# Query x key-weight products: all 16 batches in the prologue, read back from DRAM, in place of one batch at a time in the loop

**Trace summary.** One profiled execution on the slowest core, in us unless ns is written; L12 is line 12 of the kernel. 1 busy time (PEld: TensorE's weight loads), 2 busy tenths in 40 slices (PEclk: granted clock), 3 DMA queues, 4 the chain that ended last, 5 costly groups with the idle time before them and its releaser, 6 DMA issues. The chain is left out here.

```text
span 2101.0 us, 34809 instructions
## 1 busy us (share of the span) xinstructions
PE 1954.0 (93%) x11540; PEld 1745.0 (83%) x11540; DVE 1400.3 (67%) x3072; ACT 958.6 (46%) x1616; POOL 596.5 (28%) x652
## 2 busy tenths in 40 slices
PE   5899999999999999999999999999999968769998
PEld 5789898989898988888888888898988857648887
DVE  6676667767676767776767676767666437745555
ACT  4354545454545454454545453545454322225443
POOL 4050404141323223131415050504040047621110
PEclk9899999999999999999999999999999978869999
DMA  6101010101010101010000000000100130011100
GB/s 214 59 4 36 15 46 7 44 15 34 15 34 15 34 15 34 15 34 25 24 25 24 25 24 25 24 25 24 37 15 1 41 111 31 1 50 41 41 20 21
DMA packets 40874, 69.52 MB, mean 33 GB/s; under 512 B 4721, under 2 KB 26609, under 8 KB 40817
## 3 DMA queue, kind: packets, MB, share of 16 engines
q1 hardware_dynamic: 40816, 68.77, 10.8%
HBM read 58.27 MB, written 10.49 MB: 33 GB/s over the span
## 5 line engine op out<-in xcount | busy, mean ns | idle before, releaser
L218 PE MATMUL o_bank<-probT,val 128*128 128x512 f32 x2496 | 685.2, 410 | 7.6 <-DVE probT L786 5.0
L218 PE MATMUL s_bank<-keyT,qkT 128*128 128x416 f32 x3072 | 633.1, 355 | 0.0
L218 PEld LDWEIGHTS s_bank<-keyT,qkT 128*128 128x128 f32 x3072 | 570.5, 188 | 20.8
L218 PEld LDWEIGHTS o_bank<-probT,val 128*128 128x128 f32 x2496 | 438.6, 189 | 90.3 <-DVE probT L786 11.6
L745 ACT ACTIVATE prob<-prob,negmax 128x1665 f32<-128x1665 f32 x128 | 216.1, 1688 | 381.5 <-DVE negmax L813 381.5
L786 DVE TENSOR_TENSOR probT<-t_bank,probT 128x512 fp32r<-128x512 f32 x416 | 284.9, 688 | 151.8 <-ACT probT L725 144.5
L808 DVE CUSTOM_DVE_ANT_0 prob<-s_bank,bias 128x416 f32<-128x416 f32 x512 | 297.0, 587 | 102.2 <-PE s_bank L218 99.4
L725 ACT ACTIVATE probT<-t_bank 128x512 fp32r<-128x512 f32 x416 | 243.3, 592 | 250.0 <-PE t_bank L878 248.0
L878 PE MATMUL t_bank<-ident,prob 128*128 128x128 f32 x1664 | 253.3, 275 | 8.4 <-DVE probT L786 6.0
L878 PEld LDWEIGHTS t_bank<-ident,prob 128*128 128x128 f32 x1664 | 200.3, 141 | 46.5 <-DVE probT L786 13.4
L343 POOL TENSOR_TENSOR small<-stats 128x9 f32<-128x9 f32 (+1 forms) x32 | 7.0, 217 | 766.1 <-DVE stats L297 766.1
(11 more groups left out here) (196 smaller groups left out, 2139.6 us busy)
## 6 DMA issues: line engine op xcount, KB each, us to landing
stage<-in_ctx SPq DMA_DIRECT2D x48, 512.0 KB, 3.7
q_scratch<-qstage SPq DMA_DIRECT2D x4, 1024.0 KB, 4.5
y_scratch<-ystage SPq DMA_DIRECT2D x32, 128.0 KB, 1.7
yraw<-y_scratch SPq DMA_DIRECT2D x8, 512.0 KB, 3.8
stage<-in_w SPq DMA_DIRECT2D x4, 1024.0 KB, 5.4
w2raw<-in_w SPq DMA_DIRECT2D x4, 1024.0 KB, 5.6
q<-q_scratch SPq DMA_DIRECT2D x15, 256.0 KB, 2.7
mask<-in_mask SPq DMA_DIRECT2D x16, 200.1 KB, 3.2
```

The lines of the kernel that those rows point to most:

```text
L218: mm = pe.matmul(out, weights(a), moving(b), start=first and n == 0, stop=last and n == 2)
```

**Old kernel.**

- time, median of 3: 2098.61 us (2097.41 to 2104.21)
- the profiled execution: span: 2101.0 us
- TensorE busy, whole span: 93%
- TensorE / VectorE / ScalarE / GpSimd busy, 500 to 600 us: 97.48 / 69.74 / 49.35 / 27.99 us
- the same, 0 to 60 us: 31.94 / 39.13 / 28.39 / 22.97 us
- first scores of batch 0: at 61.84 us
- the query products of the prologue (192 matmuls): 24.2 us of TensorE
- DMA, whole span: 69.52 MB, mean 33 GB/s

**Computes.**

```python
xn = layer_norm(ctx, g1, b1)            # 16 x 1601 x 256
ln_lat = layer_norm(layernorm(x), g2, b2)   # 16 x 64 x 256
q = ln_lat @ Wq                         # 256 -> 16 heads x 64
k, v = split(concat([xn, ln_lat]) @ Wkv)
weight = softmax(where(mask, (q * s) @ (k * s).T, -max))
x = x + (weight @ v) @ Wout
```

**Change tried.** The prologue computes the query x key-weight products of all batches. For each of 8 head pairs, 2 halves of the batches and 2 halves of the model width, six matmuls with 64 rows and 512 columns each write two banks, one per head of the pair; the two heads stand on rows 0 to 63 and 64 to 127. ScalarE and VectorE copy one bank each into a ring of four buffers, and each buffer (512 KB) is stored to DRAM. The query products of the prologue go to 16 groups of 6 matmuls of 512 columns. In the loop event Q has no matmuls any more: the products of the next batch (1 MB) are loaded once the last event Q of the present one has split its part, and ScalarE and VectorE split them into `qkT` from SBUF. Event B and `qblk` are gone. In the prologue the centring of batch 0's rows goes from VectorE to GpSimd, and the low parts of the query and value weights change engine as well.

```diff
-    def q_block_high(self, act, n, queries):
-
-        for h in range(2):
-            s = slice(h * L, h * L + L)
-            act.activation(self.W["qblk"][s, :, 0, s], queries[s, :, :], ACT.Copy).then_inc(self.qblk_high, 1)
-
+    def load_q(self, sp, index):
+
+        sp.dma_start(self.qk32[:, :, :, :, :].rearrange("p a k h l -> p (a k h) l"),
+                     self.qk_scratch[:, :, index, :]).then_inc(self.q_in, 16)
...
-                         qstage[:, 4 * t:4 * t + 4, :, :].rearrange("p b a l -> p b (a l)")).then_inc(q_out, 16)
-        sp.wait_ge(q_out, 16 * 4)
+        for m in range(4 * PAIRS):
+            n, k = m // 2, m % 2
+            pair, half = n % PAIRS, n // PAIRS
+            sp.wait_ge(qk_even, m + 1)
+            sp.wait_ge(qk_odd, m + 1)
+            at = (2 * pair + k) * 2
+            sp.dma_start(F.qk_scratch[:, at:at + 2, 8 * half:8 * half + 8, :].rearrange("p h b l -> p h (b l)"),
+                         qk_stage[:, m % QK_RING, :, :]).then_inc(F.qk_out[m % QK_RING], 16)
+            if m == 2 * PAIRS + 2:
+                for s in range(QK_RING):
+                    sp.wait_ge(F.qk_out[s], 16 * (2 * PAIRS // QK_RING))
+                F.load_q(sp, 0)
...
+        def absorb(m):
+            act.wait_ge(qk_full, m + 1)
+            if m >= QK_RING:
+                act.wait_ge(F.qk_out[m % QK_RING], 16 * (m // QK_RING))
+            act.activation(qk_stage[:, m % QK_RING, 0, :], qk_bank[2 * (m % 3)][:, :], ACT.Copy).then_inc(qk_even, 1)
...
-                pair = 2 * (n % 4) + half
-                for k in range(KD):
-                    mm = split_pair(pe, bank[n % 4][:, half * 256:(half + 1) * 256],
-                                    lambda q: wq[:, k, q, pair * P:(pair + 1) * P],
-                                    lambda q: latT[:, k, q, t * 256:(t + 1) * 256], k == 0, k == KD - 1)
...
+                mm = pe.transpose(qk_bank[n][:, t * P:(t + 1) * P], x[:, 4 * half + t, k * P:(k + 1) * P], W["ident"][:, :])
+            mm.then_inc(lat_full, 1)
+        pe.wait_ge(wl_done, 1)
+
+        def gemm(n):
+            pair, half = n % PAIRS, n // PAIRS
+            s = slice(half * 512, half * 512 + 512)
+            pe.wait_ge(lat_low, 2 + 2 * half)
+            if n >= 2:
+                pe.wait_ge(gemm_low, n - 1)
+            for k in range(KD):
+                mm = split_pair(pe, q_bank[n % 2][:, :], lambda q: wq[:, k, q, pair * P:(pair + 1) * P],
+                                lambda q: latT[:, k, q, s], k == 0, k == KD - 1)
+            mm.then_inc(gemm_full, 1)
+
+        def absorb(m):
+
+            n, k = m // 2, m % 2
+            pair, half = n % PAIRS, n // PAIRS
+            s = slice(half * 512, half * 512 + 512)
+            pe.wait_ge(lat_low, 4)
+            pe.wait_ge(wl_done, 2)
+            pe.wait_ge(gemm_low, n + 1)
+            if m >= 3:
+                pe.wait_ge(qk_even, m - 2)
+                pe.wait_ge(qk_odd, m - 2)
+            for r, (a, b) in enumerate(HL3):
+                for h in range(2):
+                    rows = slice(h * L, h * L + L)
+                    mm = pe.matmul(qk_bank[2 * (m % 3) + h][:, :], wk[rows, pair, a, k * P:(k + 1) * P],
+                                   qT[rows, b, pair, s], start=r == 0, stop=r == 2)
+            mm.then_inc(qk_full, 1)
+        tiles(gemm, absorb, lambda n: None)
...
             wait(sp, mask_done, n, 2, 0)
-            wait(sp, qblk_done, n, 2, 0)
-            sp.dma_start(q32[:, :, :], F.q_scratch[index]).then_inc(q_in, 16)
+            wait(sp, q_done, n, 8, 0)
+            if n.turn is None and n.off == 1:
+
+                for s in range(QK_RING):
+                    sp.wait_ge(F.qk_out[s], 16 * (4 * PAIRS // QK_RING))
+            F.load_q(sp, index)
...
+                    i = e[1]
+                    wait(act, q_in, b, 16, 16)
+                    wait(act, score_out, b, 32, 4 * i - 4)
+                    act.activation(qkT[:, i % 2, :, 0, :], qk32[:, i, :, :, :].rearrange("p k h l -> p k (h l)"),
+                                   ACT.Copy).then_inc(q_high, 1)
                 if kind == "K":
...
+                    i = e[1]
+                    wait(dve, q_high, b, 8, i + 1)
+                    dve.tensor_tensor(qkT[:, i % 2, :, 1, :], qk32[:, i, :, :, :].rearrange("p k h l -> p k (h l)"),
+                                      qkT[:, i % 2, :, 0, :].bitcast(F32), ALU.subtract).then_inc(q_done, 1)
...
                     mm.then_inc(t_full, 1)
-                if kind == "Q":
-                    i = e[1]
-                    if i == 0:
-                        wait(pe, qblk_done, b, 2, 2)
-                    for k in range(KD):
-                        mm = split_pair(pe, bank[:, k * P:(k + 1) * P],
-                                        lambda q: W["wk"][:, i, q, k * P:(k + 1) * P],
-                                        lambda q: W["qblk"][:, i, q, :], True, True)
-                    mm.then_inc(t_full, 1)
                 if kind == "K":
                     k, g = e[1:]
```

More of the change, by code:

```diff
@@ L49 @@
 STAT = [*range(1, CH + 1), 0]
+QK_RING = 4
 HL3 = ((0, 0), (0, 1), (1, 0))
@@ L138, in unit_events, with has_next @@
     return ev
+def has_next(y):
+    return ("S", 2) in y
 def t_uses(ev):
-    return [e for e in ev if e[0] in "YTQ"]
+    return [e for e in ev if e[0] in "YT"]
 K_BANK = ((0, 1), (2, 3), (2, 3), (3, 3))
@@ L263, in __init__ @@
         self.mask_done = sem("mask_done")
-        self.qblk_high = sem("qblk_high")
-        self.qblk_done = sem("qblk_done")
+        self.q_high = sem("q_high")
+        self.q_done = sem("q_done")
+        self.qk_out = [sem(f"qk_out{n}") for n in range(QK_RING)]
         self.t_full = sem("t_full")
@@ L403, in block_0 @@
     x = sb("x0_rows", [P, RT, D], F32)
-    lat = sb("lat", [P, RT, D], F32)
     latT = sb("latT", [P, KD, 2, ROWS], F32R)
-    wraw = sb("wraw", [P, 3, 2 * INNER], F32)
+    wraw = sb("wraw", [P, 2, 2 * INNER], F32)
     wq = sb("wq", [P, KD, 2, INNER], F32R)
-    qstage = sb("qstage", [P, B, PAIRS, L], F32)
+    wk = sb("wk", [P, PAIRS, 2, D], F32R)
+    qT = sb("q_all", [P, 2, PAIRS, ROWS], F32R)
+    qk_stage = sb("qk_stage", [P, QK_RING, 2, 512], F32)
     g2 = sb("g2", [P, D], F32)
@@ L417, in block_0 @@
     rboth = sb("rstd_both", [P, RT], F32)
-    bank = [ctx.enter_context(nc.psum_tensor(f"bank0_{n}", [P, 512], F32)) for n in range(4)]
+    q_bank = [ctx.enter_context(nc.psum_tensor(f"q_bank{n}", [P, 512], F32)) for n in range(2)]
+    qk_bank = [ctx.enter_context(nc.psum_tensor(f"qk_bank{n}", [P, 512], F32)) for n in range(6)]
     x_in = sem("x_in0")
@@ L431, in block_0, with tiles @@
     lat_done = sem("lat_done")
[L432 to L435, removed]
+    lat_full, lat_high, lat_low = sem("lat_full"), sem("lat_high"), sem("lat_low")
+    gemm_full, gemm_high, gemm_low = sem("gemm_full"), sem("gemm_high"), sem("gemm_low")
+    qk_full = sem("qk_full0")
+    qk_even, qk_odd = sem("qk_even"), sem("qk_odd")
     wh_done = sem("wh_done")
-    wql_done = sem("wql_done")
     wl_done = sem("wl_done")
[L439 to L442, removed]
-    first = Batch(0)
+    wv_low = sem("wv_low")
+    lat_out = sem("lat_out")
+    raw_of = [wraw[:, 0, :].rearrange("p (k n) -> p k n", k=KD), wraw[:, 1, :].rearrange("p (k n) -> p k n", k=PAIRS),
+              wraw[:, 0, :].rearrange("p (k n) -> p k n", k=KD)]
+    split_of = [wq, wk, W["wv"]]
+    first = Batch(0)
+    def tiles(gemm, absorb, after):
+        gemm(0)
+        gemm(1)
+        for n in range(2 * PAIRS):
+            for k in range(KD):
+                absorb(2 * n + k)
+            if n + 2 < 2 * PAIRS:
+                gemm(n + 2)
+            after(n)
     block = ctx.enter_context(nc.Block())
@@ L498, in _, with low_weight @@
         pool.tensor_tensor(rboth[:, :], rstd1[:, :], rstd2[:, :], ALU.mult).then_inc(rboth_done, 1)
-        pool.wait_ge(wh_done, 1)
-        for k in range(KD):
-            pool.tensor_tensor(wq[:, k, 1, :], splits[0][0][:, k, :], wq[:, k, 0, :].bitcast(F32), ALU.subtract
-                               ).then_inc(wql_done, 1)
         link(pool.memset(W["bias"][:, :], 0.0))
         F.mask_bias(pool, first)
-        for part in range(2):
-            F.deviations(pool, first, part)
+        pool.wait_ge(g1_in, 32)
+        F.prepare(pool, first)
+        pool.wait_ge(wh_done, 3)
+        pool.tensor_tensor(W["wv"][:, :, 1, :], raw_of[2], W["wv"][:, :, 0, :].bitcast(F32), ALU.subtract).then_inc(wv_low, 1)
+    def low_weight(dve, n):
+        dve.wait_ge(wh_done, n + 1)
+        dve.tensor_tensor(split_of[n][:, :, 1, :], raw_of[n], split_of[n][:, :, 0, :].bitcast(F32), ALU.subtract
+                          ).then_inc(wl_done, 1)
     @block.vector
@@ L532, in _ @@
[L532 to L543, removed]
+            dve.wait_ge(lat_high, n + 1)
@@ L545, in _, with after @@
+        def absorb(m):
+            dve.wait_ge(qk_full, m + 1)
+            if m >= QK_RING:
```

(36 more changed lines are left out.)

101 lines of the change are left out of this document (33 added, 68 removed).

**Outcome.** The kernel now needs 3.2% less time.

| | before | after |
|---|---|---|
| time, median | 2100.64 us (2097.41 to 2104.21, 4 runs) | 2032.09 us (2027.68 to 2036.69, 4 runs) |
| the profiled execution: span | 2101.0 us | 2034.9 us |
| first scores of batch 0 | 61.84 us | 89.07 us |
| one batch in the loop | 101.6 us | 95.05 us |
| TensorE busy, 500 to 600 us | 97.48 us | 98.48 us |

The ratio is 0.9675, 95% interval 0.9655 to 0.9695: 68.5 us less by the medians. The change is faster.

The account below looks back on a forecast made before the run. TensorE was taken to set the loop's pace, almost without gaps. From 2098.6 us, 99 us saved in the loop, 8 us given back and 43 us added in the prologue gave 2051 us, between 2020 and 2088 us.

Parts of the forecast that it names:

- Its signs: Whole kernel: faster by over 0.3% with chance 0.88, within 0.3% 0.02, slower 0.10; loop saves, prologue adds.
- The loop: 99 us saved: Batch loop: 79 us from eight query x key-weight events per batch, 19.7 us from waits for the block's low half.
- 8 us given back: Batch loop: without these fillers VectorE and ScalarE have less cover for keys and transposes, costing 8 us.
- The prologue: +43 us: Prologue: 192 new matmuls and 32 stores of their results overlap and together add 43 us.
- The matmuls were bounded: Prologue: 192 matmuls of 512 columns on 64 rows, 53 us one by one, 26 us with row halves side by side.
- The stores were taken at the pace of the queries' store before: Prologue: 16 MB at 1 MB per 4.5 us take 72 us, part of it under 24 us of query products.
- The load in the loop: 23 us, narrowly hidden: Batch loop: 4096 pieces of 256 B at 0.089 us on sixteen engines need 23 us, fitting narrowly in 30 us.
- The way to a slower kernel that the prediction named: Loop load: small pieces take twice that, 46 us; some 16 us stall in 15 batches, about 2290 us; slower 0.10.

**Why the prediction was right, and which term was off.**

The prediction was 2051 us in a range of 2020 to 2088 us, faster; measured was 2032 us. Its signs were right, and the difference lies almost wholly in one term.

**The loop: 99 us saved less 8 us given back; measured 95.4 us.** The prediction read, from the spacing of TensorE's instructions, that each group of six small matmuls for the query x key-weight products held back the next instruction by 0.62 us, 128 times, and that TensorE stood still for another 1.3 us per batch for the block that they multiply. With TensorE almost without gaps this is the price of the time itself, and this is the main cause of the result: one batch takes 95.05 us in place of 101.6. The first half is shown by cutting those groups in the kernel before to two of six matmuls, which alone brought it from 2101.1 to 2047.2 us, 54 us less (53 us had been expected); the second by filling the block three chunks earlier, which alone brought it to 2084.5 us, 17 us less. The two don't simply add, since VectorE's work for the block costs a wait at another place when it is only moved; taking it away altogether, as the change does, leaves none.

Less was given back than the 8 us allowed for: the wait for the keys grew by 3.8 us over 13 batches, 0.3 us each. By the rows a batch should win 5.05 us for its eight groups (0.61 to 0.72 us each) and 1.0 us of waits, 6.1 us; it wins 6.4 to 6.5 us, and the last 0.4 us have no row. That holds for the fourteen batches in the middle of the loop (1421.81 us before, 1331.99 after: 89.8 us less); its start and end, where TensorE waits in both kernels, give the other 5.6 us. So that the sum of 91 us lies only 4 us from the measured 95.4 is in part luck: it counts sixteen equal batches, each a little too cheap.

**The prologue: +43 us; measured +27.2 us up to the first scores. This is the term that was mis-sized.** The 43 us were set between a bound for the matmuls and one for the stores. The matmuls were bounded by 26 us if the two row halves run side by side and 53 us if not. They do: twelve of 64 rows take 1.59 us, sixteen times that is 25.4 us, and with all of them on the same rows the twelve took 2.97 us and the kernel 2049.8 us, 17 us more. The stores were taken at the pace of the queries' store before, 1 MB in 4.5 us, 72 us for 16 MB. But a single transfer's issue to landing is not the pace of many at once: in the prologue after, the engines move 347 GB/s between 66 and 72 us (stores and load together; 356 GB/s between 60 and 66 us with nearly all of the load left out), at which the 32 stores (16.8 million bytes) are 48 us. So the stores fit beneath TensorE's 59 us of products, except at the end, where the first load comes on top and the ring of four buffers stalls once, by 5.2 us; TensorE stands still for 2.73 and 0.79 us, and its granted clock then averages 0.72 between 72 and 78 us. With half of the stores left out the wait shrinks to 2.9 us and the first scores come at 83.1 in place of 89.1 us; with nearly all of the first load left out the longest wait is 1.0 us, and they come at 83.2 us. Both together make the stall, and splitting the load into parts moves most of its cost to the end of the block (first scores at 87.2 us, 2031.7 us).

The sum by the timelines: TensorE's products of the prologue take 59.3 us (21.98 to 81.24) in place of 24.3 (25.96 to 50.21), 35.0 us more, of which 25.4 are the new matmuls side by side, 1.2 the query products (25.4 in place of 24.3) and some 8 the waits and the lower clock; they start 4.0 us earlier, the change of blocks behind them is 3.1 us shorter (2.4 in place of 5.5 us), and the keys 0.7 us; that leaves 27.2 us. So of the 15.8 us by which the term was too high, 8.0 lie in the products and stores that it priced, and 7.8 in the start, the change of blocks and the keys, which stood in no term. The change of blocks was long before because the block ended with a wait for the queries' stores, which the change drops: the last of the four was issued at 51.2 us, and 4.5 us from issue to landing give 55.7 us, where TensorE goes on (55.66).

The start fits the low half of the query weights, which the change moves from GpSimd to VectorE. The timelines before and after, VectorE's second step of the normalisation and what GpSimd and VectorE do beside and behind it; between them single instructions of the kernel before:

```profile
15.67 8.61 DVE L524 SCALAR_TENSOR_TENSOR lat<-lat,rstd_both,b 128x256 f32<-128x256 f32 x8 [2.68 <-POOL rstd_both L498]
...
15.59 4.82 POOL L501 TENSOR_TENSOR wq<-wraw,wq 128x1024 fp32r<-128x1024 f32 x2
```

```profile
15.59 2.34 POOL L501 TENSOR_TENSOR wq<-wraw,wq 128x1024 fp32r<-128x1024 f32 x1
15.67 2.54 DVE L524 SCALAR_TENSOR_TENSOR lat<-lat,rstd_both,b 128x256 f32<-128x256 f32 x1 [2.68 <-POOL rstd_both L498]
17.89 2.52 POOL L501 TENSOR_TENSOR wq<-wraw,wq 128x1024 fp32r<-128x1024 f32 x1
18.14 2.56 DVE L524 SCALAR_TENSOR_TENSOR lat<-lat,rstd_both,b 128x256 f32<-128x256 f32 x1
...
21.99 1.62 POOL L331 TENSOR_SCALAR bias<-mask 128x1536 bf16<-128x1536 uint8 x1 [0.16 <-issue]
22.20 1.68 DVE L524 SCALAR_TENSOR_TENSOR lat<-lat,rstd_both,b 128x256 f32<-128x256 f32 x1
```

```profile
15.18 3.25 DVE L537 SCALAR_TENSOR_TENSOR x_rows<-x_rows,rstd_both,b 128x256 f32<-128x256 f32 x8 [2.68 <-POOL rstd_both L508]
18.35 2.29 DVE L518 TENSOR_TENSOR wq<-wraw,wq 128x2048 fp32r<-128x2048 f32 x1
```

The same eight instructions take 8.61 us beside GpSimd's work and 3.25 us without it, and the moved work takes 2.29 us. The 5.4 us are not spread: five of the eight take 0.47 us as in the kernel after, two start within 0.25 us of the start of a subtraction of GpSimd and end 0.28 us behind its end, after 2.54 and 2.56 us, and one goes the same way beside GpSimd's work on the mask, after 1.68 us. So 4.2 us belong to the subtractions and 1.2 us to the mask. The Trainium skill, SBUF — State Buffer, Who interferes with whom, says that a VectorE instruction with two inputs in SBUF and a GpSimd instruction that reads SBUF get in each other's way; these three instructions agree. That the start 4.0 us earlier comes from this is read from two traces, and wasn't tried by itself.

**The load in the loop: 23 us, narrowly hidden; measured 6.8 us, widely hidden.** The mean time of a packet over the whole kernel, 0.089 us, is that of packets of 1.7 KB on average; a piece of 256 B in the load takes 6.8/256 = 0.027 us of an engine, latency included. The load is issued at 711.66 us in one batch and its products are first split at 738.20 us, so some 20 us are spare. With the load cut to 2 of its 32 products the kernel took 2031.5 us: it costs nothing. The way to a slower kernel that the prediction named, 46 us per load, was thus nearly seven times too long, and its chance of 0.10 rested on a time that no load came near.

**What remains open.** The order of the two heads' matmuls makes no difference (2032.7 us with three of one head, then three of the other), because two matmuls still start together; how TensorE brings the later one forward is not shown. Nor is all of what takes the place of the keys' wait when the first split is put behind the keys: the wait shrinks by 3.7 us over 13 batches, 1.6 us come back as a wait for the split, and the batch takes no less. And what the 6 us at the first scores are worth in the time is not shown, since the part behind the loop differs by more between traces.

**What to carry to other kernels.**

Where an engine has no gaps, price what leaves its order by the spacing of instructions (here 0.62 us per group), not by the duration of one (0.80 us, 102.2/128); work that is the same small product in every turn can then be made once, in wide instructions with both row halves in use, and read back, if the read has its place in the shadow. Take the rate of many overlapping transfers from a window in which many run, not from one transfer's time to landing, and put small pieces on the side that is hidden. A wait that shrinks is a gain only if the time between two turns shrinks with it.

**What was not expected of the hardware.**

- Three of VectorE's eight instructions of the normalisation waited out a GpSimd instruction (2.54, 2.56 and 1.68 in place of 0.47 us each; eight took 8.61 in place of 3.25 us). With 4.82 us of GpSimd's work moved to the busier VectorE, where it takes 2.29 us, the products start 4.0 us earlier.
- Six 64-row matmuls run as three pairs (0.80 us) whether the two row halves alternate or three of one half stand ahead of three of the other.
- Pieces of 256 B are far cheaper in a load of 1 MB than the mean packet suggests (6.8 us for 4096, against 4.9 us in pieces of 8 KB), but at the full share in stores they reach 218 GB/s where 2 KB pieces reach 347.
- Sixteen engines moved up to 382 and 387 GB/s between HBM and SBUF in windows of 6 us (with the loads in four parts and a ring of five buffers, 66 to 72 and 72 to 78 us).
- TensorE's clock fell after a stall of a few microseconds and stayed low for part of the matmuls behind it: six score matmuls took 2.26 us at 89.07 us in the kernel after, and 1.39 us in a second run of the same kernel, where the granted clock had recovered by then.
